# Moving the expert routing of a two-layer perceiver two pipeline steps earlier

### Which function is being tuned?

```python
x = x + L0_xattn(ctx, ctx, layernorm(x))          # one head
x = x + L0_attn(layernorm(x))                     # 16 heads, relative positions
x = x + L0_ffn(layernorm(x))                      # 8 experts, top 2
x = x + L1_xattn(layernorm(x), ctx)               # 16 heads
x = x + L1_attn(layernorm(x))                     # causal, rms norm, rope
x = x + L1_ffn(layernorm(x))                      # 8 experts, top 2

# the routing of an ffn
logits = xf @ Wg
top_vals, top_idx = jax.lax.top_k(logits, 2)
gate_score = jax.nn.softmax(top_vals, axis=-1)
# out = sum over the two experts of gate * expert(xf)
```

### What does the change do?

The choice of the experts (`dve_choose`) is called at the end of VectorE's step, after the logits have been copied and the ranks placed, rather than before the division of the attention output; it begins in the step of the logits (lag 4, not 5) and is split into two parts over two steps, not three. Ranks and placing move from lag 8 to 6, the conversion to integer slots and the scatters from 9 to 7. The loop has 48 steps instead of 50.

```diff
     GROUP = 4
     READY = 8
-    AFTER = 18
+    AFTER = 16
     TOP = 12
 ...
     def pool_scatter(self, pool, n, k):
         m, s = self.m, self.s
-        g, j = self.group_at(n, 9, self.GROUP)
+        g, j = self.group_at(n, 7, self.GROUP)
 ...
     def pe_rank(self, pe, n):
         m, s = self.m, self.s
-        g, j = self.group_at(n, 8)
+        g, j = self.group_at(n, 6)
 ...
-        g, j = self.group_at(n, 9)
+        g, j = self.group_at(n, 7)
         if g is not None:
             pe.wait_ge(s["ranked"], g + 1)
 ...
     def act_slots(self, act, n):
         s = self.s
-        g, j = self.group_at(n, 9)
+        g, j = self.group_at(n, 7)
 ...
     def dve_choose(self, dve, n):
 
         s = self.s
-        g, part = self.group_at(n, 5, 3)
+        g, part = self.group_at(n, 4, 2)
 ...
             tt(first, rev, each(at), ALU.is_equal).then_inc(s["top"], 1)
-        if part == 1:
             dve.wait_ge(s["top"], top + 5)
             nc.vector.scalar_tensor_tensor(r, first, -3.0e38, l, ALU.mult, ALU.add).then_inc(s["top"], 1)
             dve.wait_ge(s["top"], top + 6)
             red(two, r, AX.X, ALU.max).then_inc(s["top"], 1)
+        if part == 1:
             dve.wait_ge(s["top"], top + 7)
             tt(eq, r, each(two), ALU.is_equal).then_inc(s["top"], 1)
 ...
             red(at, eq, AX.X, ALU.max).then_inc(s["top"], 1)
-        if part == 2:
             dve.wait_ge(s["top"], top + 10)
 ...
     def dve_place(self, dve, n, weighed):
         s = self.s
-        g, j = self.group_at(n, 8)
+        g, j = self.group_at(n, 6)
 ...
                     tail.keep(dve, t)
-                routing.dve_choose(dve, n)
                 t = at(4)
 ...
                 routing.dve_logits(dve, n, at(4))
                 routing.dve_place(dve, n, at(4))
+                routing.dve_choose(dve, n)
```

### Where does the old version spend its time?

How to read it: one execution, slowest core, us unless ns; L and a number is a source line. 1 busy time by engine, 2 the same in 40 slices (tenths; PEclk the granted TensorE clock), 3 DMA queues, 4 the chain that set the end, 5 groups by cost and what they waited for, 6 DMA issues and landing times. The chain is left out here.

```text
span 1508.5 us, 49345 instructions
## 1 busy us (share of the span) xinstructions
PE 1256.1 (83%) x15586; PEld 1094.2 (73%) x15587; DVE 995.8 (66%) x3247; ACT 839.2 (56%) x2658; POOL 837.7 (56%) x1700
## 2 busy tenths in 40 slices
PE   3998698988579994999999999999959888359990
PEld 2777688877569993777777777777748877359990
DVE  4774378886546663777777777777759999513334
ACT  1664366654234442777777777777737766135550
POOL 2673034676736663566665566656533577736661
PEclk9997588886579997999999999999979999579996
DMA  7994651221122212322111111111000000122215
GB/s 236 337 359 143 217 154 46 68 62 50 55 57 66 65 58 66 96 65 80 35 35 52 35 38 49 35 52 31 16 16 3 15 27 27 59 56 71 70 58 174
DMA packets 93087, 121.84 MB, mean 81 GB/s; under 512 B 12401, under 2 KB 66930, under 8 KB 92946
## 3 DMA queue, kind: packets, MB, share of 16 engines
q1 hardware_dynamic: 74258, 82.70, 18.2%
q0 software_dynamic: 13312, 34.69, 6.5%
q10 hardware_dynamic: 5376, 2.63, 0.6%
HBM read 89.48 MB, written 30.49 MB: 80 GB/s over the span
## 5 line engine op out<-in xcount | busy, mean ns | idle before, releaser
L1606 ACT ACTIVATE p_prob<-six,p_nm 128x257 f32<-128x257 f32 x512 | 236.5, 475 | 132.1 <-DVE p_nm L1648 122.1
L1648 DVE TENSOR_REDUCE p_nm<-six 128x2 f32<-128x514 f32 x256 | 164.8, 686 | 12.8 <-PE six L1509 12.7
L1530 PEld LDWEIGHTS six<-sb_const,p_prob 128*128 128x128 f32 x1024 | 109.7, 141 | 65.6 <-issue 59.2
L1835 POOL DMA_INDIRECT expert_outputs<-m_experts_y,m_experts_dest x144 | 142.7, 991 | 25.9 <-POOL m_experts_tiny L1834 10.1
L1856 PE MATMUL bank<-sb_w,m_experts_aT 128*128 x1152 | 154.4, 277 | 2.7 <-ACT m_experts_aT L1885 2.2
L1872 PE MATMUL six<-m_experts_xT,m_experts_w 128*128 128x128 f32 x1152 | 155.6, 279 | 0.0
L1530 PE MATMUL six<-sb_const,p_prob 128*128 128x128 f32 x1024 | 137.1, 277 | 19.4 <-issue 17.5
L791 POOL DMA_INDIRECT expert_inputs<-p_r_x,p_r_slot x128 | 126.5, 988 | 36.4 <-issue 35.5
L1856 PEld LDWEIGHTS bank<-sb_w,m_experts_aT 128*128 128x128 f32 x1152 | 140.3, 192 | 5.8 <-issue 5.6
L1872 PEld LDWEIGHTS six<-m_experts_xT,m_experts_w 128*128 128x128 f32 x1152 | 143.0, 195 | 0.4
L1390 POOL TENSOR_TENSOR p_score<-p_score,p_mx 128x512 f32<-128x512 f32 x64 | 67.2, 1050 | 132.0 <-DVE p_mx L1335 130.6
(11 more groups left out here) (293 smaller groups left out, 3548.7 us busy)
## 6 DMA issues: line engine op xcount, KB each, us to landing
ctxT_ring<-ctxT SPq DMA_DIRECT2D x32, 512.0 KB
ctxN_ring<-ctxN POOLq DMA_DIRECT2D x32, 512.0 KB, 5.6
p_ctxT<-ctxT SPq DMA_DIRECT2D x32, 512.0 KB, 3.7
m_experts_x<-expert_inputs SPq DMA_DIRECT2D x144, 64.5 KB
bd_scores<-p_rows SPq DMA_DIRECT2D x32, 256.0 KB, 2.8
p_bd<-bd_scores SPq DMA_DIRECT2D x32, 256.0 KB
sb_w<-w SPq DMA_DIRECT2D x32, 256.0 KB
p_y<-expert_outputs SPq DMA_DIRECT2D x32, 128.0 KB, 3.4
```

The lines of the kernel that those rows point to most:

```text
L1530: last = nc.tensor.transpose(turned_ps[g // 2][:, g % 2, n * P:(n + 1) * P], prob[:, b, g, n * P:(n + 1) * P], ident)
L1606: last = nc.scalar.activation(prob[:, b, g, :], scores_ps[:, g, 0:CTX], ACT.Exp, bias=nm[:, b % 2, g:g + 1], accum_out=total[:, b % 2, g:g ...
L1648: nc.vector.tensor_reduce(nm[:, b % 2, g:g + 2], scores_ps[:, g:g + 2, 0:CTX], AX.X, ALU.max, negate=True).then_inc(s[most], 1)
L1835: nc.gpsimd.indirect_dma_start(m.ys_dram[:, :], bass.IndirectOffsetOnAxis(ap=dest[:, t.par:t.par + 1], axis=0), y[:, t.par, :], None).then ...
```

### How fast was the old version?

| | |
|---|---|
| median of 3 runs | 1503.18 us |
| the profiled execution: its time, its span | 1510.29 us, 1508.5 us |
| busy: PE, DVE, ACT, POOL | 1256.1, 995.8, 839.2, 837.7 us |
| scatters of the routing (L791): count, mean, busy | 128, 988 ns, 126.5 us |
| VectorE's 15 or so small operations per group (L953 to L987) | about 0.2 us each |
| first and last scatter: first pass, second pass | 260.2 to 414.8 us, 1202.4 to 1324.3 us |

### What was predicted before the run?

The prediction took GpSimd's scatters to set the time at the ends of the two self-attention passes and counted 0 for the loops: 1503.2 - 10.1 + 0.5 = 1493.5 us, range 1485 to 1502.

### Did it help?

New time over old: 1.0043, so close to no change.

The changed kernel takes 1512.36 us (median of 42 runs, 1506.95 to 1522.32), the kernel before 1505.89 us beside it (42 runs, 1497.63 to 1513.87). The ratio is 1.0043, 95% interval 1.0030 to 1.0056: slower by about 6.5 us, where 1493.5 us was forecast. The profiled executions are only 1.5 us apart (spans 1508.5 and 1510.0 us), because that of before, at 1510.29 us, was one of its slower ones.

The account below looks back on a forecast made before the run.

Parts of the forecast that it names:

- The ends of the passes: Behind both passes' last norm factors, GpSimd does 20 scatters instead of 24: 5.1 us less per pass, 10.1 us in both.
- the slots were ready in time: Second pass's end: tile 24's slots, moved two steps forward, come just in time or cost half a microsecond.
- The loops: Steady loops of both self-attention passes: extra scatters fall into GpSimd's idle time, VectorE's work is unchanged; 0, several microseconds either way.
- the lumps: VectorE's choice in the loops: two lumps of some 1.6 and 2.1 us, largely hidden around GpSimd's norm factors step.
- The room that the forecast read from 148 busy of 188 us: First pass's loop: VectorE, busy 148 of 188 us, has room for the lumps.
- The strongest way to the other side: Loops: each lump delays the next score addition, 0.6 us, twice in 14 groups, 17 us; time 1510 us; slower 0.10.

### Why was the prediction wrong?

**The main cause** is the move of the experts' choice on VectorE: the loops of the two self-attention passes lost more than the passes' ends gained. The choice moved alone, with all scatters left where they were, made the kernel 0.46% slower (0.26 to 0.66%), as much as the whole change (0.43%, 0.30 to 0.56%). The change gathers the choice, which had been spread over three steps of four, into the ends of two neighbouring steps, and the traces show what this does. In the second self-attention pass four steps took 5.12, 5.44, 5.17 and 5.20 us before (20.9 in all), and 5.98, 5.88, 4.92 and 4.91 us after (21.7). The heavy steps grew by what was added to them; in the lightest one VectorE begins to wait for TensorE (0.74 us idle, 0.31 before), so it shrank by less than was taken away.

**TensorE's clock makes it worse.** Before, the granted clock of the second loop was 0.99; with the change it was 0.96 in one execution and 0.89 in another. It alternates between full clock (2.4 GHz) and half (1.2 GHz). In the execution at 0.89, TensorE was idle for 1.8 us of a 5.9 us step that held the choice's second part, the clock fell within that step, and in the next one TensorE was busy for all of its 6.6 us; before, these steps took 5.4 and 5.2 us at full clock. So the light steps take 6.5 and 5.3 us there and four steps 23.7 us. With TensorE's value matmuls repeated in the heavy steps, so that it idled less (0.9 us rather than 1.8 in the step just named), the second loop's clock was 1.00 and its light steps 4.8 and 4.7 us, in spite of the added work. That kernel took 0.23% longer than before (0.01 to 0.45%), an interval that overlaps the plain change's, so a gain in time isn't shown. The kernel before, given the same in the one step of its first pass that holds TensorE up, became 0.28% faster (0.09 to 0.46%), its first loop's clock going from 0.82 to 0.93. By the Trainium skill, page "TensorE: Matmul & The Clock Gate", section "What's actually happening", the throttled state is the default, and activity releases it. These traces agree: matmuls that compute nothing new raised the clock.

**The ends of the passes: right.** The forecast was 24 scatters becoming 20 behind the last norm factors, 5.1 us less per pass. Measured from the first of them to the end of the last: 30.9 us before, 25.9 us after, in both passes, and the slots were ready in time. Counted from the last score subtraction to the last scatter's end, which takes in the wait for the slots just ahead, the gain is 3.7 and 4.4 us in the first trace of the change (46.9 to 43.2, 45.0 to 40.6) and 4.1 and 4.9 us in the second. So about 8 to 9 us of the forecast 10.1 was there. With a median 6.5 us longer the loops should then have lost about 15 us (an estimate, 6.5 + 8.5): the second one lost about 6 and 13 us in the two traces. What the first one lost stays open: its two traces say -1.6 and +5.6 us against one of before, and with the clock its time moves by more than that (from 184.2 to 173.4 us with the extra matmuls).

**The loops: the step that failed.** The forecast counted 0 for them: VectorE does the same operations, "so there no work is saved", and the lumps "should be largely hidden" behind the norm factors on GpSimd. Equal work per group is not equal time when the load per step is uneven: a step costs the larger of VectorE's time and TensorE's chain, so that work moved from a step into its neighbour is paid in full in one and only partly given back in the other. And the step with the norm factors had no room: in the first pass VectorE is idle for 0.30 us of its 6.52 us before, and with nine operations of the choice in it instead of five the step takes 7.39 us. The room that the forecast read from 148 busy of 188 us lay in the other steps, most of it in the third and fourth (2.11 and 1.46 us), where VectorE waits for TensorE at half clock; three steps of choice used to fill waits like these. The choice left just those steps, and the loops, counted at 0, lost about 15 us by the estimate above. That the pass was 78% busy said nothing about the step that it moved to.

**The strongest way to the other side** was put at 1510 us with a chance of 0.10: each lump of the choice holds the next score addition back where it used to fill a wait for TensorE, 17 us in all. That is close to what happened, and the time 2 us off; it counts the place alone, and not the clock. The place alone, with the choice still in three parts but behind the division of the attention output, cost 0.36% (0.16 to 0.56%). How much is the place and how much the uneven load can't be told from the times, whose intervals overlap. One trace of each tells them apart in the second loop alone: 153.2 us before, 155.3 with the place alone, 165.8 with the place and two parts.

**A rival that fell.** After the change GpSimd waits up to 3.3 us for the slots ahead of a score subtraction, where before the norm factors hid it. With that scatter put behind the subtraction the kernel took 0.69% longer than before (0.43 to 0.94%), no less than the change. A late subtraction would hold up ScalarE's exponential and, behind it, VectorE; but in the changed kernel's lists of waits for both loops VectorE never waits for the exponential, only for TensorE's results and a few times for another copy of ScalarE's.

**Not settled.** The choice alone costs as much as the whole change, which also gains 8 to 9 us at the ends; so ranks, slots and scatters two steps earlier must lose about as much in the loops. The traces point to the first pass: with the choice alone its loop took 173.6 us at clock 0.91, with the whole change 182.6 and 189.8 us at 0.85 and 0.83 (before: 184.2 us at 0.82). The step of the norm factors takes 6.21 us with the choice alone and 7.39 us with the whole change. There placing has left the logits step, the choice's second part begins 0.6 us before GpSimd's score subtraction, and one of its operations is held up (last section); VectorE's busy time in the loop is 143.0 us with the choice alone and 149.3 us with the change, for the same 473 instructions. But this hold isn't enough to explain the loop: with TensorE kept busier it was 0.7 us shorter in four of five cases and the loop still took 188.8 us. No run isolates it.

### What carries over to other kernels?

In a software pipeline whose steps alternate between limits, count moved work step by step: what it adds to the step that it joins, by the idle time of its engine in that very step, and what the step that it leaves can give back before the next engine bounds it. An average busy share over the loop answers neither. Where a short stall of TensorE ends a stretch of full clock, its price is paid in the steps behind it, so look at the granted clock by step before judging a gain of a few microseconds.

### What was not expected of the hardware?

A small comparison of VectorE can last nine times as long as usual. Timeline of the changed kernel's first pass, VectorE:

```profile
283.28 0.29 DVE L1365 TENSOR_TENSOR p_o<-bank,p_recip 128x128 f32<-128x128 f32 x1
283.49 1.74 DVE L968 TENSOR_TENSOR p_r_same<-p_r_rest,p_r_most 128x32 f32<-128x32 f32 x1
285.26 0.37 DVE L970 TENSOR_TENSOR p_r_same<-p_r_same,p_r_rev 128x32 f32<-128x32 f32 x1
```

and GpSimd:

```profile
283.04 1.03 POOL L791 DMA_INDIRECT expert_inputs<-p_r_x,p_r_slot  x1 [0.52 <-issue]
284.10 1.06 POOL L1389 TENSOR_TENSOR p_score<-p_score,p_mx 128x512 f32<-128x512 f32 x1
```

The operation (usually 0.19 us) lasts until 285.23, when the subtraction ends (285.16). It happens in five steps of the first pass before (one of 0.92 us, four of 1.48 to 1.78 us) and in five after (1.74 to 1.79 us), each time until 0.05 to 0.06 us after the subtraction's end. Over the first loop it adds 6.6 us before, 7.8 and 7.7 us in the two traces of the change, and with the choice alone no operation of the routing lasts longer than 0.64 us: there the choice's second part begins as the subtraction ends (283.04 and 283.08 us). By the Trainium skill, page "SBUF — State Buffer", section "Who interferes with whom", a VectorE instruction with two SBUF inputs contends with a GpSimd instruction that reads SBUF, and the pair of ports that they share is an exclusive lock; the trace agrees. Its sentence that the order of issue decides who blocks does not fit the recorded times: VectorE's operation began 0.6 us ahead of the subtraction, and it was VectorE that waited. In every case in which the operation began ahead of the subtraction, GpSimd's indirect DMA was under way as the operation began; whether GpSimd holds the ports from there on, or its recorded start comes late, no run shows. An indirect DMA without a subtraction behind it (second pass, 1237.74 to 1238.73 us) left the same operation at 0.18 us.
